# Last head group of the first attention: five evictions from the ring moved from VectorE to ScalarE, and the last block's turn and output product placed ahead of gathers 1 and 2

### What is the reference?

```python
# first block: causal attention with clipped scores
scores = jnp.einsum('bhqd,bhkd->bhqk', Q, K)
scores = jnp.clip(scores, -80.0, 80.0)
scores = jnp.where(causal, scores, -jnp.inf)
weights = jax.nn.softmax(scores / jnp.sqrt(jnp.float32(d_qk)), axis=-1)
attn = jnp.einsum('bhqk,bhkd->bhqd', weights, V)
attn = attn.transpose(0, 2, 1, 3).reshape(B, S, N_HEADS * D_H)
x = x + attn @ W_O
# second block begins with
xn = (x - m) / jnp.sqrt(v + eps)
x_moe = xn[index_b, index_t]        # done as a product with a 0/1 matrix ("gather")
x1 = jnp.einsum('btd,hd->bth', xn, sw1) + sb1
...
```

### What does the change do?

ScalarE reads out `turned` (three times) and `xnT` (twice), 128x512 each, where VectorE did; VectorE still reads out `added` and raises the semaphores after `xnT`. The count `a_clip` therefore no longer includes these items, and every wait on it goes by `clip_to`; `free` waits on ScalarE for them. Behind the loop, the last block's turn follows gather 0, its transposes and output product come before gathers 1 and 2, and of the two filler products (128x512) one is left, between the transposes and the output product.

```diff
@@ -308,7 +308,7 @@
                  140: [("turned", 0, 1)], 144: [("added", 0, 1)], 153: [("xnT", 0, 1)],
                  151: [("turned", 0, 2)], 155: [("added", 0, 2)]}
         NORMALISE_AT = {138: 0, 147: 1, 158: 2}
-        VECTOR_ONLY = ("rope", "turned", "added", "xnT")
+        VECTOR_ONLY, SCALAR_ONLY = ("rope", "added"), ("turned", "xnT")
         RING, place = [], {}
         for n in range(len(UNITS)):
             for item in AHEAD.get(n, []):
@@ -319,6 +319,7 @@
                 RING.append(("scores", n, h))
         home = [pair[(m + 1) % 3] for m in range(len(RING))]
         exp_to = list(itertools.accumulate(int(item[0] not in VECTOR_ONLY) for item in RING))
+        clip_to = list(itertools.accumulate(int(item[0] not in SCALAR_ONLY) for item in RING))
         compacts = [item for item in RING if item[0] == "compact"]
 
         def mla_weights(act):
@@ -348,7 +349,7 @@
 
                 _, a, b = compacts[c]
                 cols = slice(2 * NB * b, 2 * NB * (b + 1))
-                sp.wait_ge(a_clip, place[compacts[c]] + 1)
+                sp.wait_ge(a_clip, clip_to[place[compacts[c]]])
                 first = CP // 2 if a == 0 else 0
                 for side in range(2):
                     sp.dma_start(scratch[side, a, :, first:CP, cols].rearrange("c p n -> p c n"),
@@ -392,7 +393,7 @@
             pool.wait_ge(a_z, G + 1)
             for m, (kind, n, h) in enumerate(RING):
                 if kind == "rope":
-                    pool.wait_ge(a_clip, m + 1)
+                    pool.wait_ge(a_clip, clip_to[m])
                     rope_add(pool, slice(0, 32), 1, h)
                 elif kind == "added":
                     ln_rstd_group(pool, 1, h)
@@ -457,7 +458,11 @@
                     value_copy(2)
                     value_copy(3)
                 act.wait_ge(a_scores, m + 1)
-                if kind == "scores":
+                if kind == "turned":
+                    act.activation(attnT, home[m][:, 0, :], ACT.Copy).then_inc(a_exp, 1)
+                elif kind == "xnT":
+                    act.activation(xnT[:, xcol(h)], home[m][:, 0, :], ACT.Copy).then_inc(a_exp, 1)
+                elif kind == "scores":
                     _, qb, kt = UNITS[n]
                     c = first_col(qb, kt)
                     r = 2 * n + h
@@ -537,22 +542,18 @@
                     rope_queries(h, home[m]).then_inc(a_clip, 1)
                     continue
                 if kind == "turned":
-                    dve.wait_ge(a_scores, m + 1)
-                    dve.tensor_copy(attnT, home[m][:, 0, :]).then_inc(a_clip, 1)
                     continue
                 if kind == "added":
                     dve.wait_ge(a_scores, m + 1)
                     ts = slice(4 * h, 4 * h + 4)
                     dve.tensor_tensor(x[:, ts, :], home[m][:, 0, :].rearrange("p (t n) -> p t n", t=4),
                                       x[:, ts, :], ALU.add).then_inc(a_clip, 1)
-                    dve.wait_ge(a_clip, m + 1)
+                    dve.wait_ge(a_clip, clip_to[m])
                     dve.memset(m_word, 0.0).then_inc(x_ready, 1)
                     ln_moment(dve, 1, h)
                     continue
                 if kind == "xnT":
-                    dve.wait_ge(a_scores, m + 1)
-                    dve.tensor_copy(xnT[:, xcol(h)], home[m][:, 0, :]).then_inc(a_clip, 1)
-                    dve.wait_ge(a_clip, m + 1)
+                    dve.wait_ge(a_exp, exp_to[m])
                     dve.memset(m_word, 0.0).then_inc(ln_turned, 1)
                     dve.wait_ge(ln_turned, 4 + h + 1)
                     dve.memset(m_word, 0.0).then_inc(ln_xnT, 1)
@@ -631,10 +632,10 @@
             def free(m):
                 if m < 3:
                     pe.wait_ge(a_rope, (2, 3, 4)[m])
-                elif RING[m - 3][0] == "scores":
+                elif RING[m - 3][0] in ("scores",) + SCALAR_ONLY:
                     pe.wait_ge(a_exp, exp_to[m - 3])
                 else:
-                    pe.wait_ge(a_clip, m - 2)
+                    pe.wait_ge(a_clip, clip_to[m - 3])
 
             def twist(m):
                 _, _, b = RING[m]
@@ -666,7 +667,7 @@
             def added(m):
                 _, _, b = RING[m]
                 pe.wait_ge(a_wo2, 16)
-                pe.wait_ge(a_clip, place[("turned", 0, b)] + 1)
+                pe.wait_ge(a_exp, exp_to[place[("turned", 0, b)]])
                 free(m)
                 for i in range(4):
                     ins = pe.matmul(home[m][:, 0, P * i:P * (i + 1)], attnT[:, P * i:P * (i + 1)], m_wo)
@@ -684,7 +685,7 @@
                 g, qb, kt = UNITS[n]
                 c = min(first_col(qb, kt), P)
                 if kt == 0 and g == 0:
-                    pe.wait_ge(a_clip, place[("direct", 1, qb)] + 1)
+                    pe.wait_ge(a_clip, clip_to[place[("direct", 1, qb)]])
                 if kt == 0 and qb == 0 and g:
                     pe.wait_ge(a_stack[g % 2], 192 * (g // 2 + g % 2))
                 for h in range(2):
@@ -702,7 +703,7 @@
                 j = BLOCKS.index((g, qb))
                 if kt == 0 and j >= 2:
                     pe.wait_ge(a_norm, j - 1)
-                pe.wait_ge(a_clip, place[("scores", n, 1)] + 1)
+                pe.wait_ge(a_clip, clip_to[place[("scores", n, 1)]])
                 if masked[n]:
                     pe.wait_ge(a_mask, masks_to[n])
                 for head in range(4):
@@ -746,20 +747,20 @@
                     turn(done[n - 4])
             values(len(UNITS) - 2)
             values(len(UNITS) - 1)
-            turn(len(BLOCKS) - 1)
             ln_group_tensor(pe, 1, G - 2)
             ffn_gather(pe, 0, 0)
-            ffn_gather(pe, 0, 1)
+            turn(len(BLOCKS) - 1)
             pe.wait_ge(a_norm, len(BLOCKS))
             for i in range(4):
                 ins = pe.transpose(bank[7][:, P * i:P * (i + 1)], attn[:, 4 * (G - 1) + i, :], ident[:, :])
             ins.then_inc(a_at, 1)
+            fill(pe, 1, bank[0])
             pe.wait_ge(a_atc, 1)
             for i in range(4):
                 ins = pe.matmul(bank[G - 1][:, P * i:P * (i + 1)], oT[:, 0, P * i:P * (i + 1)], m_wo)
             ins.then_inc(a_wo, 1)
+            ffn_gather(pe, 0, 1)
             ffn_gather(pe, 0, 2)
-            fill(pe, 2, bank[0])
             ln_group_tensor(pe, 1, G - 1)
             ffn_gather(pe, 0, G - 1)
 
@@ -881,7 +882,7 @@
 
             c = lambda ins: link(pool, f_pc, "f_pc", ins)
             pool.wait_ge(f_w, 13 * 16)
-            pool.wait_ge(a_clip, place[compacts[-1]] + 1)
+            pool.wait_ge(a_clip, clip_to[place[compacts[-1]]])
             c(pool.iota(f_scoli, [[P, T]], base=0, channel_multiplier=1))
             pool.tensor_copy(f_scol, f_scoli)
             c(pool.tensor_copy(f_i1, f_idx))
```

### Where does the old version spend its time?

The page is one execution under the profiler, slowest core; times in us unless marked ns, Lnnn a source line. Parts: engine busy times, 40 slices in busy tenths (PEclk is TensorE's granted clock), DMA queues, the critical chain, the costliest instruction groups (busy, mean ns, idle before and its releaser), DMA issues.

```text
span 1330.2 us, 22553 instructions
## 1 busy us (share of the span) xinstructions
PE 1233.6 (93%) x8540; PEld 874.4 (66%) x8540; DVE 912.4 (69%) x2139; ACT 715.2 (54%) x1086; POOL 515.1 (39%) x534
## 2 busy tenths in 40 slices
PE   7899998999897979799999999899997999999998
PEld 4222222233467668688888888778775899987886
DVE  6778788888556768855657576576664566767665
ACT  4888999888423228333323333355554444465554
POOL 5122253546654236333223333245653000055554
PEclk9999999899997989799999999899998999999999
DMA  3043724000100013000000000130100000102200
GB/s 76 25 73 61 132 65 61 1 2 0 41 1 1 1 47 126 1 1 2 1 2 1 2 2 2 64 128 24 41 1 1 1 1 1 65 35 95 74 7 17
DMA packets 18733, 42.56 MB, mean 32 GB/s; under 512 B 4352, under 2 KB 9696, under 8 KB 17120
## 3 DMA queue, kind: packets, MB, share of 16 engines
q1 hardware_dynamic: 17776, 40.90, 11.8%
q10 hardware_dynamic: 848, 0.21, 0.1%
HBM read 35.20 MB, written 5.90 MB: 31 GB/s over the span
## 4 chain that ended last, share of the span: by engine, by line
PE 73%; DVE 14%; ACT 6%; issue 4%; POOL 2%; POOLq 0%; ACTq 0%; DVEq 0%
PE pair L1989 12%; PE pair L2150 6%; PE pair L710 6%; PE pair L695 5%; PE pair L1787 5%; PE pair L2356 4%; ACT arena L466 4%; PE pair L1821 4%; PE pair L2329 3%; PE pair L1755 3%; PE pair L1863 2%; PE pair L1809 2%; PE pair L1846 2%; PE pair L1851 2%; PE pair L1827 2%
## 5 line engine op out<-in xcount | busy, mean ns | idle before, releaser
L466 ACT ACTIVATE arena<-pair 128x1024 f32<-128x1024 f32 (+3 forms) x320 | 260.5, 922 | 40.8 <-PE pair L695 40.3
L575 DVE TENSOR_SCALAR arena<-arena 128x1024 f32<-128x1024 f32 (+3 forms) x320 | 208.1, 676 | 47.3 <-ACT arena L466 43.5
L1989 PE MATMUL pair<-rounded 128*128 128x512 f32 x864 | 222.9, 394 | 0.0
L2060 POOL TENSOR_TENSOR arena<-arena 128x512 f32<-128x512 f32 x128 | 165.6, 1295 | 131.4 <-ACT arena L1999 130.5
L1989 PEld LDWEIGHTS pair<-rounded 128*128 128x128 f32 x864 | 162.0, 189 | 34.5 <-ACT arena L1999 0.2
L2016 DVE TENSOR_TENSOR pair<-pair,arena 128x512 f32<-128x512 f32 x144 | 100.4, 698 | 95.8 <-POOL arena L2060 91.4
L710 PE MATMUL pair<-arena 128*9 128x512 f32 (+3 forms) x1280 | 150.4, 542 | 9.2 <-DVE arena L575 7.4
L695 PEld LDWEIGHTS pair<-rounded 36*128 36x128 f32 x640 | 53.0, 187 | 139.5 <-ACT arena L466 91.5
L1569 POOL TENSOR_TENSOR arena<-arena 128x512 f32<-128x512 f32 x64 | 80.3, 1282 | 158.0 <-ACT rounded L1605 149.9
L695 PE MATMUL pair<-rounded 36*128 36x512 f32 (+1 forms) x640 | 125.9, 454 | 16.3 <-DVE rounded L564 6.1
L1999 ACT ACTIVATE arena<-pair 128x512 f32<-128x512 f32 x144 | 86.1, 598 | 96.5 <-PE pair L1989 95.8
(11 more groups left out here) (366 smaller groups left out, 2174.5 us busy)
## 6 DMA issues: line engine op xcount, KB each, us to landing
arena<-combine SPq DMA_DIRECT2D x32, 512.0 KB, 5.3
rounded<-split_parts SPq DMA_DIRECT2D x36, 192.0 KB
arena<-in_G_w SPq DMA_DIRECT2D x3, 1152.0 KB, 11.8
split_parts<-rounded SPq DMA_DIRECT2D x8, 384.0 KB, 3.7
split_parts<-rounded SPq DMA_DIRECT2D x8, 192.0 KB, 2.2
x<-in_x SPq DMA_DIRECT2D x4, 256.0 KB, 4.1
arena<-in_C_wqkT SPq DMA_DIRECT2D x1, 1024.0 KB, 4.7
arena<-in_C_wnat SPq DMA_DIRECT2D x1, 1024.0 KB, 4.9
```

What stands on the lines that cost most here:

```text
L466: act.activation(pring[:, r % 6, :, c:NB], home[m][:, :, c:NB], ACT.Exp, scale=float(1.0 / np.sqrt(np.float32(DQK)))).then_inc(a_exp, 1)
L575: dve.tensor_scalar(pring[:, r, :, c:NB], pring[:, r, :, c:NB], 1.0 / top, top, ALU.max, ALU.min).then_inc(a_clip, 1)
L1989: ins = pe.matmul(bank[mm % 2] if a == 0 else bank[2 + mm % 4], source[:, GI * e + P * i:GI * e + P * (i + 1)], xr[:, v, NB * b:NB * (b + ...
L2060: pool.tensor_tensor(g_s[:, mm % 3, :], g_s[:, mm % 3, :], weights_of(rep, b)[:, e - 1, :], ALU.mult).then_inc(g_sw, 1)
```

### How long did it take before?

| | before |
|---|---|
| median of 3 runs | 1332.29 us |
| profiled execution | 1331.95 us, span 1330.2 us |
| PE busy | 1233.6 us, 93% |
| DVE busy | 912.4 us, 69% |
| ACT busy | 715.2 us, 54% |
| POOL busy | 515.1 us, 39% |
| mean granted clock | 0.971 |
| 300 to 350 us: PE, DVE, ACT, POOL busy | 43.60, 42.81, 39.37, 35.77 us |

### What happened to the run time?

The edit saved 0.66% of the run time.

The changed kernel takes 1321.86 us in median (1319.66 to 1331.1, 20 runs), the kernel before 1332.62 us (1329.67 to 1334.7, 20 runs). The ratio is 0.9934, 95% interval 0.9922 to 0.9945, or 8.8 us less. The runs of the changed kernel lie in two clusters, 14 at 1319.7 to 1322.8 us (mean granted clock 0.973 to 0.977), the traced one among them, and 6 at 1327.7 to 1331.1 us (0.966 to 0.970), of which none was traced, so the two medians are 10.8 us apart, more than the ratio says.

What follows compares the result with a forecast made beforehand. One TensorE stream in program order, stalling in the ring and behind the loop, was taken to bound the kernel where the change acts. 3.0 (waits) + 0.7 (clock) + 0.7 (ring) = 4.4 us less gave 1327.9 us, range 1325.8 to 1330.4.

Steps and rivals of the forecast that it cites:

- the clock term: Gather 3, behind the loop: 2.86 us against 1.89 for gather 0, read as lower clock; 0.7 us of it counted as returned.
- the term that was left at nothing: Stages the diff does not touch: the sum 3.0 + 0.7 + 0.7 us holds no term for them.
- Less waiting: Behind the loop, up to group 3's transposes (361.6 us, not 364.60): 2.05 us idle and one filler go, 3.0 us.
- the 1.6 that I took: Gap between the last block's transposes and its output product, holding the remaining filler: from 1.29 us to about 1.6.
- The ring: In the loop's ring, ScalarE's reads remove stalls of 0.89 and 0.62 us, against later exponentials; net 0.7 us.
- The way I named for a time on the other side: Last head group: ScalarE bounds it, five reads cost 3 us, clock drops; about 1332.5 us, no chance of its own.

### Why the direction was right and the size was not

The prediction said 1327.9 us, at least 1325.8, by a sum of 3.0 us of waits, 0.7 us of clock and 0.7 us in the ring. Measured were 1321.86 us in median, 8.8 us less by the ratio of the runs. The steps that failed are the clock term, 0.7 us where 1.67 was measured, and the term that was left at nothing, what happens in stages that the diff does not touch, where the trace gained 2.9 us.

**Main cause, shown.** The passage from the attention to the second block: 5.04 us of the difference between the two traces, and 5.04 us again when only the order behind the loop was changed, a kernel of 1325.46 us beside 1332.32 us of before. It has two parts.

- *Less waiting: forecast 3.0 us, measured 3.37.* The idea was that the last block's turn and output product go ahead of gathers that nobody waits for, so that VectorE's add and normalisation run behind those gathers. The mechanism held to a few tenths. TensorE lost two waits (0.82 us, and 1.85 of 2.05 us), one wait for ScalarE's copy (0.69 us, now under the filler) and one filler (0.86 us), and gained a wait of 0.87 us: 0.82 + 1.85 + 0.69 + 0.86 - 0.87 = 3.35 us. The gap between the block's transposes and its product was 1.35 us, not the 1.6 that I took.
- *Clock given back: forecast 0.7 us, measured 1.67.* I compared gather 3 with gather 0 (2.86 against 1.89 us) and then discounted even that. The stretch at half clock (0.50 granted for 3.4 us) outlasted gather 3: the first products of the second block behind it took 0.63 us in place of 0.38 and 1.59 in place of 1.05. The term should have been read over the whole slow stretch. That idle time was the cause is shown by the kernel before with two more filler products in the 2.05 us wait, which left 0.34 us of it: nothing else in the program changed, the clock stayed at 1.00 there and the passage ended 1.68 us earlier. All five traces with the old wait of 2.05 us and two fillers, that of before among them, fell to half clock there; of the six in which the wait was filled or scheduled away none did. Against most executions of the old order the passage may have won more: four of the six traces with the old order lost another 1.5 to 1.7 us to a half-clock stretch at 347 to 349 us, where TensorE waits 1.70 and 0.82 us; the trace before is one of the two that did not, and none of the five with the new order did. That the new order is the reason is not shown.

**The ring: forecast 0.7 us, measured 0.95, in part by luck.** ScalarE's reads did not lengthen the loop. I had named two stalls of TensorE behind VectorE's reads of `xnT`, 0.89 and 0.62 us. Of the first 0.84 us were won and 0.23 us lost again further on. The second won nothing: the next product waits 0.50 us for ScalarE's exponential in its place. What made up for it is a stall that I had not named, 0.37 us behind the third turned block. With the `turned` reads alone on ScalarE the loop gained 0.43 us, with the `xnT` reads alone 0.53 us. The way I named for a time on the other side, five ScalarE reads of 0.6 us on the chain, did not come about: between its gains the loop of the changed kernel lost 0.23 and 0.10 us.

**What the sum had no term for: 2.9 us behind 850 us.** This step failed most: the prediction took the stages that the diff does not touch as fixed. In the trace after, a half-clock stretch at 854 us lasted 3.4 us in place of 6.8, one at 1014 us lasted 6.8 in place of 10.2, and one VectorE instruction no longer ran into GpSimd. Moving the five reads alone brought 2.9 us there, moving only the order brought nothing. What the reads do is not what counts: with five idle-time memsets of 0.06 us put back on VectorE the changed kernel took 1325.08 us and the whole late part was gone, while five spare instructions on ScalarE left it (1320.91 us). In all eleven traces the late part goes with the number of VectorE's instructions: there in the four with five fewer, absent in the five with as many as before. With only three or two reads moved the stretches at 854 and 1014 us kept their length, one VectorE instruction no longer ran into GpSimd, and the clock fell once more at 1034 us. These kernels took 1333.91 and 1333.10 us beside 1331.08 us of before, though their loop was shorter.

Together: 0.95 + 5.04 + 0.26 + 2.51 + 0.38 = 9.1 us between 285 us and the end. With the 1.03 us ahead of 285 us, which no edit explains, that is the 10.2 us between the two traced executions (1331.95 and 1321.77 us). The 8.8 us are the ratio over all runs, six of which took 1327.7 us or more and were not traced, so that 9.1 stands beside 8.8 is partly chance.

**What stays open.** How the number of VectorE's instructions reaches a place 500 us later is not shown. A quarter of a microsecond more between two VectorE instructions at 874 us, without a releaser that fits, is the nearest trace of it. The fetching of instructions is a candidate, untested: the traces hold a transfer of instructions at 878.3 us in the kernel before, by matched instructions about 1 us later in the four kernels with five fewer on VectorE, but that is 4 us behind the gap. For the stretch at 854 us the traces show something else that goes with its length. Over the 10 us ahead of it TensorE's work is the same in all eleven to 0.03 us, but against that work the stretch began 0.1 to 0.4 us later in the four kernels where it was short (854.08 to 854.20 us in the time of the trace before) than in the seven where it was long (853.82 to 854.00 us). Whether VectorE's stream sets this, or the two only coincide in these traces, no run decides. Each of these readings of the late part rests on one trace for each kernel; the sums of all stretches from 285 us on agree with the differences of the medians within 2.2 us for all ten kernels.

### What carries over to other kernels?

When one engine waits for a short chain of small steps on others, put the head of that chain ahead of work that nobody waits for, and price it twice: the wait itself, and the clock behind it, read over the whole slow stretch and not from one instruction. Here a wait of 2 us between dense TensorE stretches cost another 1.7 us; two more filler products were enough to keep them. For differences of a few microseconds in a long kernel, do not take untouched stages as fixed: split the difference by place with matched instructions, and run a null edit (the same number of idle instructions) before you credit a change with what comes far behind it. The null edit also tells how far one trace can be trusted: here it moved two stretches by 1.5 and 1.0 us with no change of the schedule.

### What did the runs show of the hardware that I had not expected?

- Five 128x1 memsets on VectorE, 0.1 us in an idle stretch, cost 3.2 us of the median; in the traces the loss of 2.9 us lies 500 us later. Five activations on ScalarE cost nothing (1331.57 us beside 1332.38, and 1320.91 beside 1321.86).
- A VectorE product with both operands in SBUF takes 0.19 us if it starts ahead of GpSimd's 128x512 product and 1.26 us if it starts 0.08 us behind it; it ended at 877.76 us, GpSimd at 877.71. The Trainium skill, "SBUF — State Buffer", section "SBUF: two separate sides", says that a VectorE operation with two SBUF inputs and a GpSimd operation that reads SBUF contend for one shared port pair, an exclusive lock held for the whole instruction. The trace agrees: the product ended with GpSimd's.
- The clock fell behind a wait of 2.05 us, with one more of 0.69 us about 5 us ahead of it, in all five traces that had both. Where TensorE waited 1.70 and 0.82 us in a row it fell in four traces and stayed up in two, though none of their edits changes these waits. I had expected that only longer waits would do this.
